# Query/value matmuls in 64-row tiles, a new order inside the attention layers, and a rebuilt expert stage

## The diff under test

In the layers the queries and values are computed with 64-row tiles, 128 columns wide. The normalised second chunk is scaled on ScalarE. The maxima and shifts of chunk 0's queries stand ahead of the second key maximum on VectorE, and their exponential and the value copy ahead of the key exponentials on ScalarE. Five calls of `keep_busy` are added. In the linear attention the state terms move one block earlier. In the experts the exponential of the gap between the two top values moves to GpSimd as a power, Gelu's table is loaded ahead, the matmuls are reordered, the store of the gates is split, the last expert's add is done by accumulating both terms in the final turn, and the output is stored in four pieces.

```diff
@@ tensor, layers
-                        last = mm(ps[:, 4 + j // 2, (j % 2) * 2 * P:(j % 2 + 1) * 2 * P], hn[:, j * P:(j + 1) * P], A("wqv"))
-                        if j % 2 == 1:
-                            last.then_inc(qv_ready, 1)
+                        for half in range(HALVES):
+                            rows = slice(half * D, (half + 1) * D)
+                            last = mm(ps[:, 4 + 2 * c + half, (j % 4) * P:(j % 4 + 1) * P], hn[rows, j * P:(j + 1) * P],
+                                      A("wqv")[rows, half * P:(half + 1) * P])
+                    last.then_inc(qv_ready, 1)
                 pe.wait_ge(k_max, i + 1)
                 mm(bank(2)[:, 0:1], C("swap"), k_own[:, :]).then_inc(k_swapped, 1)
+                keep_busy(3, 9)
...
-                    pe.wait_ge(v_tok_ready, i * 4 + (2 * c + 2))
+                    pe.wait_ge(v_tok_ready, i * NCH + (c + 1))
+                    if c == 0:
+                        keep_busy(5, 5)
...
                 last.then_inc(ctx_ready, 1)
+                keep_busy(7, 3)
                 pe.wait_ge(k_summed, i + 1)
                 mm(bank(1)[:, 0:1], C("both"), k_half[:, :]).then_inc(k_total, 1)
+                keep_busy(7, 3)
                 pe.wait_ge(ctx_masked, i + 1)
...
                 turn_queries(1)
+                keep_busy(7, 4)
                 pe.wait_ge(mix_ready, i * 2 + 2)
@@ tensor, linear attention
-                if j == NB - 1:
+                if j == NB - 2:
                     state_terms(0)
                     state_terms(1)
@@ tensor, experts (down)
                 if v >= 2:
-                    pe.wait_ge(m_added, v - 1)
+                    pe.wait_ge(m_gated, v - 1)
@@ tensor, experts (order)
-            for u in range(4):
-                up(u)
-            keep_busy(6, 8)
-            for u in range(4, 6):
-                up(u)
+            ups(0, 1, 2, 3, 4, 5)
+            pe.wait_ge(gap_ready, 1)
             down(0)
...
+            ups(8, 9)
+            pe.wait_ge(share_T_ready, 1 + NCH)
+            spread_share(0)
+            spread_share(1)
+            ups(10, 11)
+            spread_share(2)
+            spread_share(3)
...
             for v in range(2, E * NCH):
                 down(v)
-                for u in (2 * v + 4, 2 * v + 5):
-                    if u < len(units):
-                        up(u)
+                ups(2 * v + 8, 2 * v + 9)
+                if v >= (E - 1) * NCH:
+                    c = v % NCH
+                    pe.wait_ge(m_added, (E - 2) * NCH + c + 1)
+                    turn(c, chunk(hres, c))
             for c in range(NCH):
-                pe.wait_ge(m_added, (E - 1) * NCH + c + 1)
-                for j in range(4 * c, 4 * c + 4):
-                    last = nc.tensor.transpose(ps[:, c, (j % 4) * P:(j % 4 + 1) * P], hres[:, j * P:(j + 1) * P], C("ident"))
-                last.then_inc(final_turned, 1)
+                pe.wait_ge(m_gated, (E - 1) * NCH + c + 1)
+                turn(c, y_last[c]).then_inc(final_turned, 1)
@@ scalar, layers
+                act.wait_ge(hn_scaled, i + 1)
+                A_(chunk(hn, 1), chunk(norm_tmp, 1), ACT.Identity, scale=A("g1"), bias=A("b1")).then_inc(hn_ready, 1)
...
+                queries_exp(0)
+                values(0)
                 act.wait_ge(k_negmax, i + 1)
                 for c in range(NCH):
                     A_(chunk(k_exp, c), bank(c), ACT.Exp, bias=k_neg[:, 0:1],
                        accum_out=k_sums[:, c:c + 1]).then_inc(k_exped, 1)
...
+                keys_tok(0)
+                values(1)
+                queries_exp(1)
+                keys_tok(1)
@@ scalar, experts
-            act.wait_ge(gap_ready, 1)
-            A_(gap_e[:, :], gap[:, :], ACT.Exp).then_inc(gap_exped, 1)
+            nc.scalar.preload_act_table(ACT.Gelu)
@@ gpsimd
+            nc.gpsimd.tensor_tensor(gap_e[:, :], euler[:, :], gap[:, :], ALU.pow).then_inc(gap_exped, 1)
@@ vector, layers
+                ln(i * 2 + 1, 0, hn, hn_ready, gamma=A("g1"), beta=A("b1"))
+                key_max(0)
+                ln(i * 2 + 1, 1, norm_tmp, hn_scaled)
+                for b in range(2):
+                    query_max(b)
+                    query_shift(b)
+                key_max(1)
@@ vector, experts
-                order.did(STT(y_part[:, v % 2, :], bank(4 + v % 2), W("moe_b2")[:, e:e + 1], gate, ALU.add, ALU.mult))
...
+                STT(y_part[:, v % 2, :], bank(4 + v % 2), W("moe_b2")[:, e:e + 1], gate, ALU.add, ALU.mult).then_inc(m_gated, 1)
+                if e == E - 1:
+                    continue
+                dve.wait_ge(m_gated, v + 1)
                 TT(chunk(hres, c), chunk(hres, c), y_part[:, v % 2, :], ALU.add).then_inc(m_added, 1)
```

More of the change, by code:

```diff
@@ L8 @@
+import math
 from contextlib import ExitStack
@@ L241, in build @@
         gap = sb("gap", [P, NT])
+        euler = sb("euler", [P, NT])
         gap_e = sb("gap_e", [P, NT])
@@ L253, in build @@
         y_part = view(3, CH)
+        y_last = [y_part[:, c, :] for c in range(NCH)]
         share_wide = [chunk(wide[:, k * COLS:(k + 1) * COLS], c) for k in range(E - SPREAD // NCH) for c in range(NCH)]
@@ L263, in build @@
         hn_ready = sem("hn_ready")
+        hn_scaled = sem("hn_scaled")
         consts_in = sem("consts_in")
@@ L360, in build @@
         m_added = sem("m_added")
+        m_gated = sem("m_gated")
+        euler_set = sem("euler_set")
         final_turned = sem("final_turned")
@@ L445, in ids_bank, with half_tiles @@
             return ps[:, (7, 2)[c], :].bitcast(BF16)[0:HALVES * SLOTS, 0:CH]
+        def half_tiles(t, b):
+            c, half = b // 2, b % 2
+            return t[:, 8 * c:8 * c + 8, :].rearrange("p (j h) w -> p j h w", h=HALVES)[:, :, half, :]
         def state_ps(g):
@@ L495, in _ @@
                 sp.dma_start(lb[:, :], layer_b[i]).then_inc(layer_b_in, 16)
-            sp.wait_ge(share_T_ready, NCH)
-            sp.dma_start(share_dram.rearrange("h e t -> (h e) t"), share_T[0:HALVES * E, :]).then_inc(share_row_out, 16)
-            sp.wait_ge(share_row_out, 16)
+            sp.wait_ge(share_T_ready, 1 + NCH)
+            for c in range(NCH):
+                sp.dma_start(share_dram.rearrange("h e t -> (h e) t")[:, c * CH:(c + 1) * CH],
+                             chunk(share_T, c)[c * D:c * D + HALVES * E, :]).then_inc(share_row_out, 16)
+            sp.wait_ge(share_row_out, 16 * NCH)
             for k in range(E - SPREAD // NCH):
@@ L502, in _ @@
                                  share_dram[half, k + SPREAD // NCH, :].partition_broadcast(D)).then_inc(share_in[k], 16)
[L503 to L507, removed]
+            for c in range(NCH):
+                sp.wait_ge(final_tok, c + 1)
+                for half in range(HALVES):
+                    at = half * COLS + c * CH
+                    sp.dma_start(out[0, at:at + CH, :].rearrange("(j p) d -> p j d", p=P),
+                                 out_tok[:, 4 * c:4 * c + 4, half * D:(half + 1) * D]).then_inc(stored, 16)
+            sp.wait_ge(stored, 16 * HALVES * NCH)
         @block.gpsimd
@@ L532, in _ @@
                     nc.gpsimd.tensor_tensor(f_rstd_sb[:, g, :], f_sumsq[:, g, :], minus_half[:, :], ALU.pow).then_inc(f_rstd, 1)
+            nc.gpsimd.memset(euler[:, :], math.e).then_inc(euler_set, 1)
             for b in range(4):
@@ L538, in _ @@
                                         k_decay[:, :].unsqueeze(1).broadcast_to([P, 4, D]), ALU.mult).then_inc(d_kd_ready, 1)
+            pool.wait_ge(d_spent, NB)
+            nc.gpsimd.memset(share_T[:, :], 0.0).then_inc(share_T_ready, 1)
+            pool.wait_ge(euler_set, 1)
+            pool.wait_ge(gap_ready, 1)
+            nc.gpsimd.tensor_tensor(gap_e[:, :], euler[:, :], gap[:, :], ALU.pow).then_inc(gap_exped, 1)
         @block.tensor
@@ L930, in down, with ups, spread_share @@
                 last.then_inc(m_down, 1)
-            for u in range(4):
-                up(u)
-            keep_busy(6, 8)
-            for u in range(4, 6):
-                up(u)
+            def ups(*which):
+                for u in which:
+                    if u < len(units):
+                        up(u)
+            def spread_share(v):
+                c = v % NCH
+                if v >= NCH:
+                    pe.wait_ge(share_w_ready, v - NCH + 1)
+                rows = slice(c * D, (c + 1) * D)
+                mm(bank(6 + c), C("pick_first")[rows, v // NCH * P:(v // NCH + 1) * P], chunk(share_T, c)[rows, :]).then_inc(share_w_ps, 1)
+            ups(0, 1, 2, 3, 4, 5)
+            pe.wait_ge(gap_ready, 1)
             down(0)
-            for u in range(6, 8):
-                up(u)
+            ups(6, 7)
             down(1)
@@ L942, in _, with turn @@
             for j in range(NB):
-                last = nc.tensor.transpose(ps[0:HALVES * E, 6 + j // 4, (j % 4) * P:(j % 4 + 1) * P],
-                                           share[:, 2 * j:2 * j + 2, :].rearrange("p h e -> p (h e)"), C("ident"))
```

(78 more changed lines are left out.)

## What the kernel has to compute

```python
for l in range(4):                                   # the layers
    h = _ln(x, g1[l], b1[l])
    q, k, v = h @ Wq[l], h @ Wk[l], h @ Wv[l]        # 8 heads of 8
    q = softmax(q, axis=-1) * scale                  # over the 8 of a head
    k = softmax(k, axis=-2)                          # over all tokens
    ctx = einsum('bhnd,bhne->bhde', k, v)
    x = x + einsum('bhnd,bhde->bhne', q, ctx) @ Wo[l] + bo[l]
    h = _ln(x, g2[l], b2[l])
    x = x + gelu(h @ W1[l] + bf1[l]) @ W2[l] + bf2[l]
...
S_new = blk * S + einsum('bhcd,bhce->bhde', ki * k_dec, vi)      # linear attention
out = intra + einsum('bhcd,bhde->bhce', qi * q_dec, S)           # intra + state term
...
top_vals, top_idx = top_k(xn @ Wr + br, 2)           # the experts
w_full = spread(softmax(top_vals), top_idx)
for e in range(8):
    y_e = gelu(xn @ W1[e] + b1[e]) @ W2[e] + b2[e]
    y = y + y_e * w_full[..., e, None]
```

## The kernel as it stood

| | us |
|---|---|
| median of three runs | 530.72 |
| the profiled execution's own time | 531.03 |
| its span | 528.8 |
| TensorE busy / VectorE busy / ScalarE busy | 461.1 / 336.6 / 332.4 |
| mean granted clock, window 90 to 120 us | 0.89 |
| the same, 120 to 150 us | 0.96 |
| the same, 150 to 180 us / 180 to 210 us | 0.92 / 0.89 |
| the same, 480 to 529 us (experts) | 0.92 |
| state-term matmuls ahead of the last output block (465.80 us) | 0.82 |
| issue of the two final stores | 524.62 |

### Its profile

How to read it: one execution, slowest core, us unless ns; L and a number is a source line. 1 busy time by engine, 2 the same in 40 slices (tenths; PEclk the granted TensorE clock), 3 DMA queues, 4 the chain that set the end, 5 groups by cost and what they waited for, 6 DMA issues and landing times.

```text
span 528.8 us, 9680 instructions
## 1 busy us (share of the span) xinstructions
PE 461.1 (87%) x2880; PEld 288.8 (55%) x2880; DVE 336.6 (64%) x892; ACT 332.4 (63%) x888; POOL 150.6 (28%) x157
## 2 busy tenths in 40 slices
PE   2699989888888689788799999999999988699995
PEld 1443325542442442532688888888988844364221
DVE  2266743562542642733698989989989948945574
ACT  1035664348447537455899999999999964035463
POOL 5700403000000000000377777777767712000000
PEclk9999999979979979979999999999999999998899
DMA  6478100000000000000000000000000000000821
GB/s 251 115 184 262 48 2 0 1 0 18 16 17 0 15 17 15 0 0 0 1 0 0 0 0 0 0 0 0 0 0 0 0 0 3 1 1 1 189 55 40
DMA packets 13329, 16.59 MB, mean 31 GB/s; under 512 B 3120, under 2 KB 12144, under 8 KB 13056
## 3 DMA queue, kind: packets, MB, share of 16 engines
q1 hardware_dynamic: 12656, 15.00, 10.1%
q10 hardware_dynamic: 144, 1.22, 0.6%
q0 software_dynamic: 512, 0.13, 0.2%
HBM read 15.70 MB, written 0.66 MB: 31 GB/s over the span
## 4 chain that ended last, share of the span: by engine, by line
issue 46%; PE 21%; POOL 21%; DVE 5%; ACT 3%; DMA 2%; POOLq 1%; ACTq 0%
PE ps L544 21%; POOL f_rstd_sb L532 18%; POOL ids L514 3%; DMA ids<-id_table,idx 1%; DVE act_h L1168 1%; ACT squares L990 1%; POOL wide L524 1%; DVE space L1174 1%; ACT logs L995 1%; DMA idx<-token_idx 1%; DVE space L1168 1%; POOLq L531 1%; POOLq L529 0%; DVE space L1171 0%; DVE norm_tmp L1174 0%
## 5 line engine op out<-in xcount | busy, mean ns | idle before, releaser
L532 POOL TENSOR_TENSOR f_rstd_sb<-f_sumsq,minus_half 128x4 f32<-128x4 f32 x120 | 120.8, 1007 | 211.5 <-DVE f_sumsq L1406 211.5
L544 PE MATMUL ps<-ct,space 128*128 128x128 f32 x480 | 89.6, 309 | 4.2 <-ACT space L1085 1.6
L1174 DVE SCALAR_TENSOR_TENSOR space<-ps,f_c_gain,space 128x128 f32<-128x128 f32 x240 | 73.1, 346 | 18.0 <-ACT space L1075 10.9
L544 PEld LDWEIGHTS ps<-ct,space 128*128 128x128 f32 x480 | 66.7, 188 | 17.2 <-ACT space L1085 10.3
L544 PE MATMUL ps<-f_w,space 128*128 128x128 f32 x480 | 73.2, 275 | 0.0
L1085 ACT ACTIVATE space<-space 128x128 f32<-128x128 f32 x240 | 68.2, 310 | 2.7 <-DVE space L1174 0.4
L544 PEld LDWEIGHTS ps<-f_w,space 128*128 128x128 f32 x480 | 63.0, 192 | 0.0
L1080 ACT ACTIVATE f_squares<-ps 128x128 f32<-128x128 f32 x240 | 61.6, 278 | 0.3 <-PE ps L544 0.3
L1075 ACT ACTIVATE space<-ps,f_c 128x256 f32<-128x256 f32 x120 | 55.4, 462 | 3.8 <-PE ps L544 1.2
L770 PE MATMUL ps<-ct,space 128*128 128x128 f32 x240 | 52.0, 298 | 1.2 <-DVE space L1168 1.2
L1168 DVE TENSOR_TENSOR space<-ps,f_rstd_sb 128x256 f32<-128x256 f32 x120 | 49.8, 415 | 0.8 <-POOL f_rstd_sb L532 0.8
(11 more groups left out here) (238 smaller groups left out, 693.5 us busy)
## 6 DMA issues: line engine op xcount, KB each, us to landing
space<-id_dram SPq DMA_DIRECT2D x5, 768.0 KB, 6.4
wide<-share_dram SPq DMA_DIRECT2D x12, 256.0 KB, 6.7
wide<-id_dram SPq DMA_DIRECT2D x3, 768.0 KB, 10.7
ct<-consts ACTq DMA_DIRECT2D x1, 1192.0 KB, 6.0
wt<-weights SPq DMA_DIRECT2D x1, 1150.0 KB, 8.7
la<-layer_a SPq DMA_DIRECT2D x4, 225.5 KB, 2.6
lb<-layer_b SPq DMA_DIRECT2D x4, 194.5 KB, 2.4
space<-id_dram SPq DMA_DIRECT2D x3, 256.0 KB, 4.4
```

What stands on the lines that cost most here:

```text
L532: nc.gpsimd.tensor_tensor(f_rstd_sb[:, g, :], f_sumsq[:, g, :], minus_half[:, :], ALU.pow).then_inc(f_rstd, 1)
L544: return nc.tensor.matmul(o, l, r, start=start, stop=stop, **kw)
L1174: return V.scalar_tensor_tensor(out=o, in0=a, scalar=s, in1=b, op0=op0, op1=op1)
```

## Expected

Long dependent chains, not one full engine, were taken to bound the kernel. Gains of 6.4 (layers), 6.5 (experts), 0.3 (ending) and 0.7 (state terms), less 1 for late gates, made 12.9 us: 517.8 us, range 511.5 to 523.5.

## Measured

Faster: a run takes 2.9% less time than it did.

The changed kernel takes 515.12 us (median of 4 runs, 514.54 to 515.66), the kernel before 530.93 us beside it: ratio 0.9706, 95% interval 0.9686 to 0.9726. The forecast was 517.8 us. The profiled spans are 513.5 and 528.8 us.

What follows compares the result with a forecast made beforehand.

Steps and rivals of the forecast that it cites:

- the sum of 12.9 us: Whole kernel: 6.4 layers, 6.5 experts, 0.3 ending, 0.7 state terms, less 1 us for late gates, giving 517.8 us.
- one term was set to zero: Layers: filler matmuls' delay of some tenths and a higher granted clock were set against each other.
- 0.4 to 0.6 us off that wait: Layers: 64-row tiles run side by side, shortening the swap matmul's wait behind chunk 1's query/value matmuls by 0.4 to 0.6 us.
- Tiles and order together, 1.6 us a layer: Layers: shorter swap wait, ScalarE's idle time filled and TensorE's query turn moved sum to 1.6 us a layer, 6.4 in four.
- I set the two against each other: Layers: fillers may delay a small matmul by some tenths and may hold the clock higher than 0.89 to 0.96.
- Experts, 6.5 us: Experts: table load off the path and up-matmuls filling holes; 2.07 us step reached 4.5 us earlier, two us of up-matmuls done.
- 0.3 for the ending: Output: loses an add of 0.69 us but TensorE turns twice, a gain of about 0.3 us.
- less 1 us for late gates: Experts: 1 us taken off because gates from DRAM possibly arrive after their step.
- The deduction: Experts: the 1 us taken off for gates from DRAM possibly arriving after their step.
- the pace of 2.07 us a step: Experts: TensorE sets 2.07 us a step from the first DRAM gate; waiting for the gated product changes nothing in it.
- State terms, 0.7 us: Linear attention: state terms ahead of the last block gain 0.7 us.
- The other side, 534 us with the fillers on the path: Fillers cost 2.9 us a layer, 11.5 in all, and experts' gates stay late: about 534 us; chance of slower 0.03.

Runs made afterwards that it cites:

- the layer part alone: The kernel before with only the change inside the layers (64-row tiles, new order, scaling on ScalarE, fillers): 521.59 us against 531.03, ratio 0.9811.

## Afterwards

### Why the prediction was right in time and where its steps missed

The time, 515.1 us, is inside the range given, 511.5 to 523.5; the sum of 12.9 us stands against 15.8 measured, because one term was set to zero. The layers gained 3.6 us more than forecast and nothing made up for it; that the time still lies inside is owed to the width of the range.

**The main cause.** Two thirds of the gain, 10.0 of 15.3 us of span, come from the four attention layers, where the half with the attention fell from 31.4 to 28.5 us a layer. Of those 2.9 us, 1.5 to 1.6 are TensorE's clock: before, every layer ran some 7 us at a granted clock of 0.50, from the context matmuls to the second layer norm, and after at 1.00. With nothing but the filler matmuls (`keep_busy`, whose results nobody reads) added to the kernel before, the half took 29.86 us, all of it at 1.00. The other 1.3 are the order of the work: with the old order put back into the changed kernel, the half took 29.76 us instead of 28.47. The fillers are not the only way to the clock: the changed kernel without them took 516.63 us, not to be told from 515.12 in those runs, and its halves at full clock took 28.12 and 28.19 us.

**Swap matmul, "0.4 to 0.6 us off that wait".** The small matmul that swaps the halves of the key maximum was to stop waiting behind the second chunk's query and value matmuls. That wait fell as said, by 0.56 us: from its input's end to its start it was 0.65 us before and 0.09 after (sixteen matmuls in 1.16 us; with 128 rows in the same place 1.95, and the kernel 518.86 us). But the swap itself came only 0.21 us earlier, as the prediction left out what the move of the second chunk's scaling to ScalarE would cost: it takes 0.81 us there against 0.55 on VectorE, and one more hand-over, so chunk 1's key matmul started 0.34 us later. And the key exponential came only 0.06 us earlier, since a query maximum of 0.43 us on VectorE, which has to wait for TensorE first, now ends after the swap and not before it. The Trainium skill, "TensorEngine Tiling (Array Packing)", Key Properties, says that different tiles can load and multiply in parallel; the 1.16 against 1.95 us agree.

**Tiles and order together, 1.6 us a layer.** Right in mechanism and nearly in size. At equal clock, with fillers in both, tiles and order took the half from 29.86 to 28.47 us, 1.4 us a layer. In the traces before and after, the last key copy came 0.97 us earlier and the masked context 1.65, the last part of which had been at half clock before. That the turn of chunk 0's queries would no longer hold up the last context matmuls was right too: before, they started 0.97 us after the last key copy had ended, in the changed kernel 0.22 us.

**"I set the two against each other": fillers on the path against a better clock.** This is the step that failed. The fillers cost 0.3 to 0.35 us a layer (halves at full clock of 28.12 and 28.19 us without them, 28.47 and 28.50 with them); what the clock gave back, that cost already taken off, was 1.5 to 1.6 us a layer. The rows for it could be had from the trace of the kernel before: the means of 0.89 to 0.96 in the layers are nothing but stretches of 7 us at 0.50, and in one the four mix matmuls took 3.53 us against 1.90. Against it stand the up matmuls of layer 1, which took 1.3 us longer than before as the half clock moved there. The layers gave 10.0 us and not 6.4. The Trainium skill, "TensorE: Matmul & The Clock Gate", Part 1, says that "the default state is throttled, and activity releases the throttle"; the two levels of 0.50 and 1.00 agree, and so do the fillers, which carry no result.

**Experts, 6.5 us and 0.3 for the ending, less 1 us for late gates.** The sizes, in sum 5.2 us against 5.8 forecast, are each a little off. Counted from the logits, the first gate read from DRAM was used 3.4 us earlier and not 4.5, the further steps gained 1.6 and not 2 from the up matmuls done ahead, the ending 0.2. The deduction never came due: VectorE waited for TensorE there, not for the transfer. Of the 3.4 us, 2.2 were there when the gates' turn started and 1.5 at the first gated product (12.40 us after the logits before, 10.95 after): the turn took 1.50 us as matmuls and 1.04 as transposes, with up matmuls behind it before the first spread. The other 2.0 came in the four steps up to the first gate from DRAM, and there the kernel before ran some three microseconds at 0.50, as it did once more right behind the logits; the rebuilt stage had none. So part of the gain is likely clock and not order. In two kernels with the rebuilt stage and such a stretch right behind the logits it took 46.1 us and not 45.1; no run has the old stage without half clock, so the share stays open. That waiting for the gated product would leave the pace of 2.07 us a step as it was held.

**State terms, 0.7 us.** Right: 0.70 us for the stage, 54.62 to 53.92, each with some three microseconds at half clock in it, and 53.91 with nothing changed in the layers. In three kernels with the new state terms and no half clock there it took 52.65 or 52.66 us, so that stretch costs another 1.3 us.

**The other side, 534 us with the fillers on the path** (its own terms, 530.7 plus 11.5 less 6.4, 0.7 and 0.3, give 534.8) did not come: of the fillers' 2.9 us a layer only 0.3 to 0.35 lay on the path, and the experts' gates were not late.

### What to carry to other kernels

A mean granted clock of 0.9 in a stage of chained small matmuls should be looked up in stretches of one microsecond: it may be one long stretch at 0.50. What such a stretch costs is read from the chain and not from its length: taking 7 us of it away gave 1.5 to 1.6 us a layer here, net of the fillers' cost, and one layer with three microseconds of it took 1.4 us longer than the next without, while the four mix matmuls in it took almost twice their time. Work that fills TensorE's gaps is judged by the stages behind it too, since half clock avoided in one stage turned up in others, and here the new order held the clock without fillers in two attention halves of three. Two stages are compared at the same clock, or the clock is named as part of the difference. Moving one chunk's independent work ahead of a global maximum pays on the engine that idles there (1.3 us a layer), while moving a short operation to another engine lost 0.3 us of it again.

### What the runs showed of the hardware that was not expected

- Half clock moves. With fillers alone or the layer part alone, the layers lost their long stretches, and the old expert stage had ten microseconds at 0.50 to 0.53 and took 53.6 us in both against 50.3; TensorE is shown busy in all ten. The iterations, whose code nobody touched, took 1 to 2 us longer in five of eight profiles, all with half clock in them. Why just there stays open.
- GpSimd's power took 1.01 us for 128 x 4 values in the iterations and 2.90 us for 128 x 16 in the experts. The exponential that it replaces took 0.21 us on ScalarE. It cost little here: VectorE waited 0.16 us for it.
- The start of the kernel, the same in all versions, put the first layer's squares at 89.1 to 93.3 us from one profiled execution to another, more than some of the differences asked about. Stages cut at the same instructions repeated within 0.1 us where the code and the clock in them were the same.
